# A 16-layer selective scan on eight cores: four products of zeros a step, the split's remainder in PSUM, and a new order of calls

## The chip, the cores and the metric

The kernel runs as one program on the 8 cores of one Trainium2 chip. Each core holds 4 of the 32 images (144 tokens of 192 channels) and works alone; nothing is exchanged. The time is device microseconds of the slowest core.

## The reference, cut to what matters

The reference is a small vision tower: patch embedding, then attention and feed-forward blocks, then 16 layers of a selective scan (Mamba), a last mixture of experts, and the residual sums between them. The change lies in the 16 scan layers alone:

```python
def selective_scan(u, dt, A, Bm, Cm, Dp):
    def step(h, inp):
        u_t, dt_t, B_t, C_t = inp
        dA = jnp.exp(dt_t[:, :, None] * A)
        h = dA * h + (dt_t * u_t)[:, :, None] * B_t[:, None, :]
        y = jnp.einsum('bin,bn->bi', h, C_t)
        return (h, y)
    ...
def mamba_layer(x, p):
    h = rmsnorm(x, nw)
    u, z = jnp.split(jnp.einsum('blh,ch->blc', h, in_w), 2, axis=-1)
    u = jax.nn.silu(causal_conv(u, cw, cb))
    proj = jnp.einsum('bli,ci->blc', u, xp_w)      # dt_r (48), B (16), C (16)
    dt = jax.nn.softplus(jnp.einsum('blr,ir->bli', dt_r, dtw) + dtb)
    y = selective_scan(u, dt, -jnp.exp(a_log), Bm, Cm, dp) * jax.nn.silu(z)
    return x + jnp.einsum('bli,hi->blh', y, ow)
```

There are 36 tokens an image, 384 inner channels (three tiles of 128 partitions) and 16 states.

## The kernel before, in words

`l3_mamba` (L1300) cuts the core's 144 tokens into two groups of 72 (two images each). A **step** is one group in one layer, so there are 32 steps (`STEPS`), and step s + 2 needs the result of step s. The order of the work is written out by hand: each engine has its own loop over steps with a list of calls (GpSimd from L1853, TensorE from L1869, ScalarE from L1898, VectorE from L1925), and each call waits on semaphores counted per step. An engine runs its list strictly in order, so a call that waits holds everything behind it on its engine.

The 16 states go as 8 **units** of two. For each unit:
- `drive` (L1742, VectorE) multiplies dt·u with the row of B for the two states, 128x432, into one of two PSUM banks;
- the decays exp(dt·A) come from ScalarE, for units 0 to 3 as 24 small instructions (`decays`, L1695), for units 4 to 7 as one (`unit_decays`, L1725) on exponents that GpSimd makes (`exponents`, L1712);
- `scan` (L1761, VectorE) runs the recurrence over the 36 tokens, 128x432;
- `read_pool` (L1752, GpSimd) multiplies the states with the row of C in SBUF;
- `sum_y` (L1787, TensorE) adds the two states into the bank of y, as two products with the identity; a product of float32 shows as two records in the trace.

The rows of B and C are spread over all partitions by TensorE: `fill` (L1664), six times a step, with a picking matrix times `m_parts`. `m_parts` is the float32 projection cut into three bfloat16 parts on VectorE by `split` (L1600): a cast to `first`, the remainder `rest` = made - `first`, a cast of it to `second`, and the last part. ScalarE copies half of the fills to SBUF for GpSimd (`copy_rows`, L1685). Even fills serve VectorE's drives, odd ones these copies; two fills share a bank with the ones before them, so fill 0 of a step waits for the third copy of the step before, fill 2 for the first copy, and fills 3 and 5 for the drives of units 2 and 5.

Beside that each step prepares the next one: `square`, `mean`, `root` (norm), `u_proj`, `scale_u`, `taps` (convolution, 12 small VectorE instructions), `clip_u`, `exp_u`, `silu_u` (three ScalarE exponentials between two VectorE instructions), `low_proj`, `copy_low`, `bc_proj`, `dt_proj`, `exp_dt`, `series_dt`, `soften`, `dt_u`, and for the gate z_proj, `clip_z`, `exp_z`, `silu_z`. `gate` (L1797, VectorE) takes y when all 8 sums are in; behind it `skip_y` and `out_proj` (TensorE) and `add_out` (L1819, VectorE) close the step.

The lines that the steps below touch:

```python
dve.tensor_copy(second[:, :], rest[:, :]).then_inc(sem["split3"], 1)                      # L1611
dve.tensor_tensor(dtu[:, s % 2, :, :], dt[:, s % 2, :, :], u_of(s), ALU.mult)             # L1661
elif s or f:
    pe.wait_ge(sem["rows_copied"], (s * FILLS + f) // 2)                                  # L1676
```

Of the kernel before, what the change touches and what calls it, by code (L numbers as in the profile page):

```python
# [87 lines left out]
def build(nc, a, out):  # L88
# [8 lines left out]
    def sb(stack, name, shape, dt=F32):  # L97
        return stack.enter_context(nc.sbuf_tensor(name, shape, dt))

    with ctx:  # L100
# [1199 lines left out]
        def l3_mamba():  # L1300
# [15 lines left out]
            with ExitStack() as st:  # L1316
# [10 lines left out]
                low = sb(st, "m_low", [DR + 1, W])  # L1327
                first = sb(st, "m_first", [3 * BCR, W], BF16)
                rest = sb(st, "m_rest", [3 * BCR, W])
# [15 lines left out]
                names = ("cleared", "norm_got", "pick_got", "picked", "a_exped", "a_set", "squared", "ms_made", "logged", "rstd_made", "normed",  # L1345
# [70 lines left out]
                def mean_of():  # L1416
                    return ps[:, OUT_BANK, KC * W:(KC + 1) * W]

# [78 lines left out]
                def taps(dve, s):  # L1497
                    if not there(s):
                        return
                    if s:  # L1500
                        dve.wait_ge(sem["split2"], s)
# [97 lines left out]

                def split(dve, s):  # L1600
# [8 lines left out]
                    dve.scalar_tensor_tensor(rest[:, :], first[:, :], rest_of[:, 0:1], made, ALU.mult, ALU.add).then_inc(sem["split2"], 1)  # L1609
                    dve.wait_ge(sem["split2"], s + 1)  # L1610
                    dve.tensor_copy(second[:, :], rest[:, :]).then_inc(sem["split3"], 1)  # L1611
# [3 lines left out]
                    dve.scalar_tensor_tensor(parts[:, s % 2, :], second[:, :], rest_of[:, 1:2], rest[:, :], ALU.mult,  # L1615
                                             ALU.add).then_inc(sem["split4"], 1)

# [222 lines left out]
                with nc.Block() as block:  # L1840
# [7 lines left out]
                    @block.gpsimd  # L1848
                    def _(pool):
                        starts = decay[:, :, :, :, :].rearrange("p s n j (b t) -> p (s n j b) t", t=N)[:, :, 0:1]  # L1850
                        pool.memset(starts, 0.0)
                        pool.memset(low[:, :], 1.0).then_inc(sem["cleared"], 1)
                        for s in range(-3, STEPS):  # L1853
                            read_pool(pool, s + 2, 3)
                            read_pool(pool, s + 2, 4)
                            exponents(pool, s + 2, 6)
                            exponents(pool, s + 2, 7)
                            read_pool(pool, s + 2, 5)
                            read_pool(pool, s + 2, 6)
                            read_pool(pool, s + 2, 7)  # L1860
                            exponents(pool, s + 3, 4)
                            read_pool(pool, s + 3, 0)
                            read_pool(pool, s + 3, 1)
                            exponents(pool, s + 3, 5)
                            read_pool(pool, s + 3, 2)

                    @block.tensor
                    def _(pe):
                        for s in range(-1, STEPS + 1):  # L1869
# [19 lines left out]
                            dt_proj(pe, s + 1)  # L1889
                            fill(pe, s + 1, 0)  # L1890
# [3 lines left out]
                    def _(act):  # L1894
# [3 lines left out]
                        for s in range(0, STEPS + 1):  # L1898
                            copy_rows(act, s - 1, 0)
                            decays(act, s - 1, 2)  # L1900
                            decays(act, s - 1, 3)
                            decays(act, s - 1, 4)
                            decays(act, s - 1, 5)
                            decays(act, s - 1, 6)
                            unit_decays(act, s - 1, 4)
                            decays(act, s - 1, 7)
                            square(act, s)
                            copy_rows(act, s - 1, 1)
                            root(act, s)
                            unit_decays(act, s - 1, 5)  # L1910
                            fold_norm_next(act, s)
                            exp_u(act, s)
                            unit_decays(act, s - 1, 6)
                            set_a_next(act, s)
                            copy_low(act, s)
                            unit_decays(act, s - 1, 7)
                            copy_rows(act, s - 1, 2)
                            exp_dt(act, s)
                            exp_z(act, s)
                            decays(act, s, 0)  # L1920
                            decays(act, s, 1)

                    @block.vector
                    def _(dve):
                        for s in range(-1, STEPS + 1):  # L1925
                            add_out(dve, s - 1)
                            drive(dve, s, 4)
                            scan(dve, s, 3)
                            scan(dve, s, 4)
                            drive(dve, s, 5)  # L1930
# [4 lines left out]
                            drive(dve, s, 6)  # L1935
                            scan(dve, s, 5)
                            silu_u(dve, s + 1)
                            drive(dve, s, 7)
                            scan(dve, s, 6)
                            split(dve, s + 1)  # L1940
                            clip_z(dve, s + 1)
                            series_dt(dve, s + 1)
                            soften(dve, s + 1)
                            scan(dve, s, 7)
                            dt_u(dve, s + 1)
                            silu_z(dve, s + 1)
                            drive(dve, s + 1, 0)
                            drive(dve, s + 1, 1)
                            scan(dve, s + 1, 0)
# [216 lines left out]
```

## Time and profile before

| | us |
|---|---|
| median of 3 runs | 979.54 (976.87 to 980.93) |
| the profiled execution, its own time | 984.49 |
| its span, slowest core (core 1) | 982.7 |
| the eight cores' spans | 966.8 to 982.7 |
| `add_out` of the first and of the last step, from the span's start | 314.2 and 946.8 |
| VectorE busy, whole span | 718.2 (73%) |
| TensorE busy, whole span | 789.2 (80%) |

The profiled execution is 4.95 us above the median. The page cuts the span into 40 slices; the scan layers are the long even stretch from the twelfth slice to the last but two. Starts and durations below are microseconds from the span's start unless they say ns. "Idle before" is the time for which an engine stood still ahead of an instruction, with what released it. An engine's consecutive instructions overlap by some 0.08 us in these records where the second does not depend on the first, so what an instruction costs is read from start to start. The granted clock (PEclk) is 1.00 at 2.4 GHz and 0.50 at 1.2 GHz.

### The profile page before, as it was taken

Reading aid. Unit: us, or ns where it says so; the run is one execution under the profiler, and the core shown is the slowest. Engines: PE = TensorE matmul, PEld = TensorE weight load, DVE = VectorE, ACT = ScalarE, POOL = GpSimd, SP = SyncE. Lnnn points to the kernel's source line nnn. Section 1 sums busy time; section 2 is a strip of 40 time slices with the busy share of each in tenths; the row PEclk is TensorE's granted clock in tenths of the full one; section 3 lists DMA queues with packets and bytes.
Section 4 is the critical chain, followed back from the end, with each engine's and each line's share of the span. In section 5 each row is a group of like instructions: output and inputs, shape, how many; then the busy total and the mean of one; then the engine's idle time right before and its main releaser. Section 6 shows DMA issues by size and latency. Waiting matters only on the chain. (4 is left out here: it accounts for less than half of the span.)

```text
span 982.7 us, 16999 instructions; the slowest of 8 cores (966.8 to 982.7 us)
## 1 busy us (share of the span) xinstructions
PE 789.2 (80%) x5386; PEld 684.0 (70%) x5386; DVE 718.2 (73%) x1709; ACT 551.9 (56%) x1722; POOL 402.6 (41%) x409
## 2 busy tenths in 40 slices
PE   4865768767668888888888888888887888888866
PEld 3655657656667777777777777768776777777745
DVE  2353324231167899999999999998999989999931
ACT  3132231223455567776677766777667776677621
POOL 1000000010034455556555655565655656555630
PEclk7756857555657788788888888987889878888865
DMA  8203223300000111011110110201112011000010
GB/s 200 68 1 113 67 52 107 102 1 1 1 0 1 26 34 59 1 58 30 31 59 1 59 30 30 59 2 58 27 34 59 1 59 29 31 1 1 1 35 5
DMA packets 17841, 37.67 MB, mean 38 GB/s; under 512 B 4471, under 2 KB 11920, under 8 KB 17528
## 3 DMA queue, kind: packets, MB, share of 16 engines
q1 hardware_dynamic: 17752, 36.59, 13.4%
q8 instruction: 43, 0.70, 0.3%
q14 instruction: 46, 0.38, 0.1%
HBM read 36.47 MB, written 0.11 MB: 37 GB/s over the span
## 5 line engine op out<-in xcount | busy, mean ns | idle before, releaser
L1758 POOL TENSOR_TENSOR m_hid<-m_hid,m_rows 128x432 f32<-128x432 f32 x256 | 279.8, 1098 | 268.2 <-DVE m_hid L1771 216.4
L1792 PE MATMUL ps<-m_hid,ident 128*128 128x216 f32 x1024 | 307.6, 441 | 1.8 <-POOL m_hid L1758 1.7
L1771 DVE TENSOR_TENSOR_SCAN m_hid<-m_decay,ps 128x432 f32<-128x432 f32 x256 | 261.2, 1041 | 0.8 <-ACT m_decay L1707 0.6
L1792 PEld LDWEIGHTS ps<-m_hid,ident 128*128 128x128 f32 x1024 | 220.3, 239 | 7.0 <-POOL m_hid L1758 2.8
L1707 ACT ACTIVATE m_decay<-m_dt,m_a_neg 128x70 f32<-128x70 f32 x768 | 196.8, 340 | 0.0
L1749 DVE TENSOR_TENSOR ps<-m_dtu,ps 128x432 f32<-128x432 f32 x256 | 150.8, 601 | 1.1
L1720 POOL TENSOR_TENSOR m_exponent<-m_dt,m_a_neg 128x432 f32<-128x432 f32 x128 | 116.4, 919 | 18.4 <-DVE m_dt L1654 18.4
L1679 PE MATMUL ps<-m_parts,m_pick 96*128 96x72 bf16 x1024 | 81.2, 225 | 43.4 <-DVE m_parts L1615 35.3
L1679 PEld LDWEIGHTS ps<-m_parts,m_pick 96*128 96x128 bf16 x1024 | 68.5, 118 | 66.2 <-DVE m_parts L1615 39.7
L1526 ACT ACTIVATE m_eu<-m_eu 128x216 f32<-128x216 f32 x32 | 12.3, 383 | 108.5 <-DVE m_eu L1517 108.5
L1732 ACT ACTIVATE m_decay<-m_exponent 128x420 f32<-128x420 f32 x128 | 69.0, 539 | 4.1 <-POOL m_exponent L1720 4.0
L267 POOL MEMSET at_v<- 72x408 f32 x3 | 1.3, 434 | 150.2 <-POOLq L126 150.2
L1460 PEld LDWEIGHTS ps<-m_hn,m_w_in 96*128 96x128 f32 x384 | 49.3, 204 | 15.1 <-issue 15.0
L1506 DVE SCALAR_TENSOR_TENSOR ps<-m_us,m_w_mid,ps 128x70 f32<-128x70 f32 (+2 forms) x288 | 59.0, 282 | 0.0
L1460 PE MATMUL ps<-m_hn,m_w_in 96*128 96x72 f32 x384 | 52.5, 290 | 6.0 <-DVE m_hn L1439 6.0
L1784 PEld LDWEIGHTS ps<-m_u,m_diag_d 128*128 128x128 f32 x192 | 27.6, 217 | 38.6 <-issue 38.6
L1460 PE MATMUL ps<-xn,m_w_in 96*128 96x72 f32 x384 | 52.9, 291 | 0.0
L1784 PE MATMUL ps<-m_u,m_diag_d 128*128 128x72 f32 x192 | 31.7, 308 | 23.8 <-DVE m_yz L1804 23.8
L1460 PEld LDWEIGHTS ps<-xn,m_w_in 96*128 96x128 f32 x384 | 49.1, 205 | 0.0
L1692 ACT ACTIVATE m_rows<-ps 128x432 f32<-128x432 f32 (+1 forms) x96 | 45.1, 469 | 1.8 <-PE ps L1679 1.8
L1815 PE MATMUL ps<-m_yz,m_w_scan 128*96 128x72 f32 x384 | 44.5, 274 | 0.5 <-DVE m_yz L1804 0.5
L1815 PEld LDWEIGHTS ps<-m_yz,m_w_scan 128*96 128x96 f32 x384 | 41.7, 190 | 1.1 <-DVE m_yz L1804 1.1
(279 smaller groups left out, 1171.8 us busy)
## 6 DMA issues: line engine op xcount, KB each, us to landing
m_w_in<-in_m_w_in SPq DMA_DIRECT2D x16, 576.0 KB
m_w_scan<-in_m_w_scan SPq DMA_DIRECT2D x16, 313.5 KB
m_w_mid<-in_m_w_mid SPq DMA_DIRECT2D x16, 223.5 KB
m_diag_d<-in_m_diag_d SPq DMA_DIRECT2D x16, 192.0 KB
moe_w<-in_moe_w SPq DMA_DIRECT2D x2, 1344.0 KB, 10.7
f_w<-in_f_w SPq DMA_DIRECT2D x4, 576.0 KB, 7.3
m_w_dt<-in_m_w_dt SPq DMA_DIRECT2D x16, 73.5 KB
f_w<-in_f_w SPq DMA_DIRECT2D x2, 384.0 KB
```

The lines of the kernel that those rows point to most:

```text
L1460: last = pe.matmul(place, w_in[:, slot(s), k, first_col:first_col + 128], source[:, k, :], start=k == 0, stop=k == KC - 1)
L1506: dve.scalar_tensor_tensor(o, images(us[:, j, :])[:, :, :N - back], conv_w(s, j, 3 - back), o, ALU.mult, ALU.add).then_inc(sem["tapped"], 1)
L1679: last = pe.matmul(ps[:, row_bank(s, f), at * W:(at + 1) * W], pick[:, place, :], parts[:, s % 2, :], start=True, stop=True)
L1707: last = act.activation(images(decay[:, s % 2, n, j, :])[:, :, 1:], images(dt[:, s % 2, j, :])[:, :, 1:], ACT.Exp, scale=a_neg[:, slot(s), ...
L1720: engine.tensor_tensor(exponent_of(unit), every_state(dt[:, s % 2, :, :]), scales, ALU.mult).then_inc(sem["exponents_made"], 1)
L1732: act.activation(unit_of(decay, s, unit).rearrange(every_image, t=N)[:, :, 1:], exponent_of(unit).rearrange(every_image, t=N)[:, :, 1:], A ...
L1749: dve.tensor_tensor(driven(unit).rearrange("p (n j t) -> p n j t", n=STATES_PER_UNIT, j=JC), every_state(dtu[:, s % 2, :, :]), row_of_dve( ...
L1758: pool.tensor_tensor(mine, mine, spread(rows[:, s % 2, unit, :]), ALU.mult).then_inc(sem["pool_read"], 1)
L1771: dve.tensor_tensor_scan(unit_of(hid, s, unit).rearrange("p n j t -> p (n j t)"), unit_of(decay, s, unit).rearrange("p n j t -> p (n j t)" ...
L1784: pe.matmul(chunk(Y_BANK, j), diag_d[:, slot(s), j, :], u_of(s)[:, j, :], start=j == 0, stop=False, skip_group_check=True)
L1792: last = pe.matmul(ps[:, Y_BANK, :JW], ident[:, :], hid[:, s % 2, n, :, :].rearrange("p j t -> p (j t)"), start=False, stop=unit == SUM_OR ...
L1815: last = pe.matmul(ps[:CP, OUT_BANK, m * W:(m + 1) * W], w_scan[:, slot(s), j, ST + 1 + m * CP:ST + 1 + (m + 1) * CP], yz[:, j, :], start= ...
```

## The change

Four things are edited. (1) `rest`, the remainder in `split`, moves from SBUF to columns 288 to 359 of the bank of the convolution; `taps` of the next step therefore waits for the fourth instruction of `split` and not the second. (2) TensorE runs four more products a step (`warm`), the identity times a 128x216 buffer of zeros that GpSimd clears once, onto columns 216 to 431 of the bank of y, which nobody reads; they stand between `dt_proj` and fill 0 of the same step, and wait for nothing. (3) On VectorE `gate` goes ahead of `drive` 2, `add_out` ahead of `drive` 3, `drive` 5 behind `clip_u`, `drive` 6 behind `silu_u`, `clip_z` out of the split's neighbourhood to the place ahead of `scan` 5, and `silu_z` from behind `dt_u` to the place ahead of `drive` 7. (4) On ScalarE `exp_z` goes ahead of `copy_low`; `unit_decays` 7 and the third `copy_rows` go behind `exp_dt`; `unit_decays` 4 goes behind the second `copy_rows`; `fold_norm_next` and `set_a_next` move a few places. On GpSimd `exponents` 4, 5, 6 and 7 are spread between the reads. The loops of GpSimd, ScalarE and VectorE are also written from another starting point.

```diff
@@ buffers
+                still = sb(st, "m_still", [128, JW])
                 first = sb(st, "m_first", [3 * BCR, W], BF16)
-                rest = sb(st, "m_rest", [3 * BCR, W])
@@
+                def warm(pe, s, f):
+                    if not there(s):
+                        return
+                    pe.matmul(ps[:, Y_BANK, JW:2 * JW], ident[:, :], still[:, :], start=False, stop=False, skip_group_check=True)
@@ taps
                     if s:
-                        dve.wait_ge(sem["split2"], s)
+                        dve.wait_ge(sem["split4"], s)
@@ split
+                def rest_at():
+                    return ps[:3 * BCR, CONV_BANK, JW + W:JW + 2 * W]
...
-                    dve.scalar_tensor_tensor(rest[:, :], first[:, :], rest_of[:, 0:1], made, ALU.mult, ALU.add).then_inc(sem["split2"], 1)
+                    dve.scalar_tensor_tensor(rest_at(), first[:, :], rest_of[:, 0:1], made, ALU.mult, ALU.add).then_inc(sem["split2"], 1)
                     dve.wait_ge(sem["split2"], s + 1)
-                    dve.tensor_copy(second[:, :], rest[:, :]).then_inc(sem["split3"], 1)
+                    dve.tensor_copy(second[:, :], rest_at()).then_inc(sem["split3"], 1)
...
-                    dve.scalar_tensor_tensor(parts[:, s % 2, :], second[:, :], rest_of[:, 1:2], rest[:, :], ALU.mult,
+                    dve.scalar_tensor_tensor(parts[:, s % 2, :], second[:, :], rest_of[:, 1:2], rest_at(), ALU.mult,
                                              ALU.add).then_inc(sem["split4"], 1)
@@ gpsimd
+                        pool.memset(still[:, :], 0.0).then_inc(sem["stilled"], 1)
...
-                        for s in range(-3, STEPS):
+                        for s in range(-2, STEPS):
+                            read_pool(pool, s + 1, 7)
+                            read_pool(pool, s + 2, 0)
+                            exponents(pool, s + 2, 4)
+                            read_pool(pool, s + 2, 1)
+                            exponents(pool, s + 2, 5)
+                            read_pool(pool, s + 2, 2)
                             read_pool(pool, s + 2, 3)
+                            exponents(pool, s + 2, 6)
                             read_pool(pool, s + 2, 4)
-                            exponents(pool, s + 2, 6)
+                            read_pool(pool, s + 2, 5)
                             exponents(pool, s + 2, 7)
-                            read_pool(pool, s + 2, 5)
                             read_pool(pool, s + 2, 6)
-                            read_pool(pool, s + 2, 7)
-                            exponents(pool, s + 3, 4)
-                            read_pool(pool, s + 3, 0)
-                            read_pool(pool, s + 3, 1)
-                            exponents(pool, s + 3, 5)
-                            read_pool(pool, s + 3, 2)
@@ tensor
+                        pe.wait_ge(sem["stilled"], 1)
                         for s in range(-1, STEPS + 1):
...
                             dt_proj(pe, s + 1)
+                            warm(pe, s, 0)
+                            warm(pe, s, 1)
+                            warm(pe, s, 2)
+                            warm(pe, s, 3)
                             fill(pe, s + 1, 0)
                             sum_y(pe, s, 5)
@@ scalar
+                        for s in range(-1, STEPS + 1):
+                            fold_norm_next(act, s)
                             unit_decays(act, s - 1, 5)
+                            set_a_next(act, s + 1)
+                            unit_decays(act, s - 1, 6)
                             exp_u(act, s)
+                            exp_z(act, s)
                             copy_low(act, s)
+                            exp_dt(act, s)
                             unit_decays(act, s - 1, 7)
                             copy_rows(act, s - 1, 2)
                             decays(act, s, 0)
                             decays(act, s, 1)
+                            copy_rows(act, s, 0)
+                            decays(act, s, 2)
+                            decays(act, s, 3)
+                            decays(act, s, 4)
+                            decays(act, s, 5)
+                            decays(act, s, 6)
+                            decays(act, s, 7)
+                            square(act, s + 1)
+                            copy_rows(act, s, 1)
+                            unit_decays(act, s, 4)
+                            root(act, s + 1)
@@ vector
                         for s in range(-1, STEPS + 1):
+                            scan(dve, s - 1, 6)
+                            split(dve, s)
+                            series_dt(dve, s)
+                            soften(dve, s)
+                            scan(dve, s - 1, 7)
+                            dt_u(dve, s)
+                            drive(dve, s, 0)
+                            drive(dve, s, 1)
+                            scan(dve, s, 0)
+                            gate(dve, s - 1)
+                            drive(dve, s, 2)
+                            scan(dve, s, 1)
+                            scan(dve, s, 2)
                             add_out(dve, s - 1)
+                            drive(dve, s, 3)
                             drive(dve, s, 4)
                             scan(dve, s, 3)
                             scan(dve, s, 4)
                             scale_u(dve, s + 1)
                             scale_x(dve, s + 1)
                             taps(dve, s + 1)
                             clip_u(dve, s + 1)
+                            drive(dve, s, 5)
+                            clip_z(dve, s + 1)
                             scan(dve, s, 5)
                             silu_u(dve, s + 1)
+                            drive(dve, s, 6)
+                            silu_z(dve, s + 1)
                             drive(dve, s, 7)
```

## Rows read from the trace of the kernel before

**Rows 1.** The page: VectorE's busy time in 40 equal slices, in tenths.
```profile
DVE  2353324231167899999999999998999989999931
```
**Rows 2.** L1823 (`add_out`): ns min/median/max, first and last start.
```profile
L1823 DVE TENSOR_TENSOR xn<-xn,ps x32: 289/290/301, 314.2 to 946.8; 96x144 f32<-96x144 f32 x32
```
**Rows 3.** What VectorE waited for, 314.2 to 946.8: us in total, times, longest.
```profile
DVE m_yz L1804 <- PE ps L1792: 13.2, 21, 3.3
DVE xn L1823 <- PE ps L1815: 6.8, 6, 1.2
DVE m_us L1491 <- PE ps L1460: 4.2, 5, 2.3
```
**Rows 4.** Timeline of VectorE over one step: start, us, instruction [idle before].
```profile
573.40 0.35 DVE L1550 TENSOR_TENSOR m_u<-m_eu,ps 128x216 f32<-128x216 f32 x1
573.67 0.60 DVE L1749 TENSOR_TENSOR ps<-m_dtu,ps 128x432 f32<-128x432 f32 x1
574.18 1.05 DVE L1771 TENSOR_TENSOR_SCAN m_hid<-m_decay,ps 128x432 f32<-128x432 f32 x1
575.14 0.20 DVE L1607 CAST m_first<-ps 96x72 bf16<-96x72 f32 x1
575.38 0.28 DVE L1609 SCALAR_TENSOR_TENSOR m_rest<-m_first,m_rest_of,ps 96x72 f32<-96x72 bf16 x1
575.70 0.91 DVE L1611 CAST m_second<-m_rest 96x72 bf16<-96x72 f32 x1
576.64 0.29 DVE L1615 SCALAR_TENSOR_TENSOR m_parts<-m_second,m_rest_of,m_rest 96x72 bf16<-96x72 bf16 x1
...
578.27 1.04 DVE L1771 TENSOR_TENSOR_SCAN m_hid<-m_decay,ps 128x432 f32<-128x432 f32 x1
579.23 0.36 DVE L1661 TENSOR_TENSOR m_dtu<-m_dt,m_u 128x216 f32<-128x216 f32 x1
...
583.07 0.38 DVE L1804 TENSOR_TENSOR m_yz<-m_zs,ps 128x216 f32<-128x216 f32 x1 [0.55 <-PE ps L1792]
...
588.90 0.37 DVE L1491 TENSOR_TENSOR m_us<-ps,m_rs 128x216 f32<-128x216 f32 x1
...
595.57 0.20 DVE L1607 CAST m_first<-ps 96x72 bf16<-96x72 f32 x1
```
**Rows 5.** L1611 and L1607, the two casts of the split: ns min/median/max.
```profile
L1611 DVE CAST m_second<-m_rest x32: 194/900/1141, 279.7 to 922.3; 96x72 bf16<-96x72 f32 x32
L1607 DVE CAST m_first<-ps x32: 200/202/229, 279.1 to 921.8; 96x72 bf16<-96x72 f32 x32
```
**Rows 6.** Timeline of GpSimd, the same step.
```profile
575.46 1.10 POOL L1758 TENSOR_TENSOR m_hid<-m_hid,m_rows 128x432 f32<-128x432 f32 x1 [0.73 <-ACT m_rows L1692]
579.46 1.10 POOL L1758 TENSOR_TENSOR m_hid<-m_hid,m_rows 128x432 f32<-128x432 f32 x1 [2.90 <-DVE m_hid L1771]
```
**Rows 7.** Timeline of TensorE, the same step.
```profile
574.97 0.89 PE L1587 MATMUL ps<-m_low,m_w_dt 49*128 49x72 f32 x6
576.99 0.54 PE L1679 MATMUL ps<-m_parts,m_pick 96*128 96x72 bf16 x6 [1.13 <-DVE m_parts L1615]
...
581.24 1.79 PE L1792 MATMUL ps<-m_hid,ident 128*128 128x216 f32 x4
...
585.50 0.97 PE L1792 MATMUL ps<-m_hid,ident 128*128 128x216 f32 x4
...
587.15 1.53 PE L1460 MATMUL ps<-xn,m_w_in 96*128 96x72 f32 x12
```
**Rows 8.** Two stretches of that step: us, busy of each engine, granted clock, DMA.
```profile
576.45:583.04 6.59, 6.04 (x30) 4.85 (x30) 5.93 (x13) 6.49 (x25) 3.11 (x4) 0.51 0.01 2
583.04:596.70 13.66, 11.90 (x98) 10.56 (x98) 13.53 (x32) 9.02 (x28) 8.93 (x10) 0.99 0.34 105
```
**Rows 9.** Timeline of ScalarE, the same step.
```profile
574.99 0.39 ACT L1692 ACTIVATE m_rows<-ps 128x288 f32<-128x288 f32 x1
...
576.69 0.35 ACT L1634 ACTIVATE ps<-m_ed 128x216 f32<-128x216 f32 x1
```

More of the change, by code:

```diff
@@ L1344, in l3_mamba @@
                 weights = [S(f"m_weights_{i}") for i in range(SLOTS)]
-                names = ("cleared", "norm_got", "pick_got", "picked", "a_exped", "a_set", "squared", "ms_made", "logged", "rstd_made", "normed",
+                names = ("cleared", "stilled", "norm_got", "pick_got", "picked", "a_exped", "a_set", "squared", "ms_made", "logged", "rstd_made", "normed",
                          "folded", "rstd_placed", "u_made", "u_scaled", "tapped", "u_clipped", "u_steps", "u_exped", "u_ready", "z_made", "z_clipped", "z_steps", "z_exped", "z_ready", "low_made", "low_copied", "bc_made",
@@ L1897, in _ @@
                         set_a(act, 0)
[L1898 to L1909, printed above, removed]
+                        for s in range(-1, STEPS + 1):
+                            fold_norm_next(act, s)
                             unit_decays(act, s - 1, 5)
-                            fold_norm_next(act, s)
+                            set_a_next(act, s + 1)
+                            unit_decays(act, s - 1, 6)
                             exp_u(act, s)
-                            unit_decays(act, s - 1, 6)
-                            set_a_next(act, s)
+                            exp_z(act, s)
                             copy_low(act, s)
+                            exp_dt(act, s)
                             unit_decays(act, s - 1, 7)
                             copy_rows(act, s - 1, 2)
-                            exp_dt(act, s)
-                            exp_z(act, s)
                             decays(act, s, 0)
                             decays(act, s, 1)
+                            copy_rows(act, s, 0)
[9 more added lines that the diff above has]
+                            root(act, s + 1)
                     @block.vector
@@ L1929, in _ @@
                             scan(dve, s, 4)
-                            drive(dve, s, 5)
                             scale_u(dve, s + 1)
@@ L1934, in _ @@
                             clip_u(dve, s + 1)
-                            drive(dve, s, 6)
+                            drive(dve, s, 5)
+                            clip_z(dve, s + 1)
                             scan(dve, s, 5)
                             silu_u(dve, s + 1)
+                            drive(dve, s, 6)
+                            silu_z(dve, s + 1)
                             drive(dve, s, 7)
[L1939 to L1949, printed above, removed]
-                            drive(dve, s + 1, 2)
-                            gate(dve, s)
-                            scan(dve, s + 1, 1)
-                            scan(dve, s + 1, 2)
-                            drive(dve, s + 1, 3)
             with ExitStack() as st:
```

## The prediction

> **What bounds it now.** I read the page first. In the scan layers VectorE is busy for 90% or more of nearly every slice [rows 1]. The start of the first and last `add_out` gives the size of the matter: 632.6 us for 31 steps, 20.4 us a step [rows 2]; all else in the span (350 us) is not touched by the change. What VectorE waited for in that stretch is the third view: 13.2 us for y ahead of `gate`, 6.8 us for `out_proj` ahead of `add_out`, 4.2 us for `u_proj` ahead of `scale_u`, all three released by TensorE [rows 3]. That is 24.2 us in all, under 4% of the stretch. So VectorE's own list of instructions sets the step, and only what shortens that list, or takes those waits away, can count.
>
> One step of VectorE, from one first cast of the split to the next, is 575.14 to 595.57, 20.43 us, with a single wait of 0.55 us in it, at `gate` [rows 4]: 19.88 us of work. Two things in it stand out. The second cast takes 0.91 us where the first, of the same 96x72 elements, takes 0.20 us; over all 32 steps the second has a median of 900 ns and a least value of 194 ns, the first stays between 200 and 229 [rows 5]. The cast ends at 576.61, just behind GpSimd's read at 576.56, which began before it [rows 6]: the SBUF-to-SBUF cast is held until GpSimd is done. And the wait at `gate` stems from TensorE: three fills and three sums run without a pause from 576.99 to 583.03, 6.04 us [rows 7], at a granted clock of 0.51, while behind them it is 0.99 [rows 8]. Two products of a sum take 1.79 us in the first stretch and 0.97 us in the second [rows 7]. The fall comes after TensorE stood still for 1.13 us between `dt_proj` and fill 0, where it waits for the split [rows 7].
>
> **The change, part by part.**
>
> *The remainder in PSUM.* The cast then reads PSUM, as the first cast does: 0.20 us in place of 0.90 [rows 5]. Writing the remainder to PSUM instead of SBUF, and reading it in the split's last instruction: priced at nothing, since VectorE's instructions here already mix both memories and the remainder's instruction, with a PSUM input, takes 0.28 us against 0.29 us for the last one with none [rows 4]; bounds -0.05 to +0.05 a step. Gain 0.70 us x 32 = 22.4 us (bounds 0, if the cast is held from PSUM too, and 22.6, at the least value of 194 ns). The later signal for `taps` costs nothing: the split has ended a whole half step before `taps`.
>
> *Four products of zeros.* One is half a sum of a unit: 0.48 us at the full clock, 0.90 us at the low one [rows 7], so 1.9 or 3.6 us a step. What hides them is the hole that TensorE has anyway between `dt_proj` and fill 0. To see its length I lay out the new list from the start of `scan` 6 (time 0). The end of `silu_u` lies ahead of that by `drive` 6, `silu_z` and `drive` 7 (0.51 [rows 4], some 0.3, 0.51) less an overlap of 0.08, so at -1.25. In the trace `silu_u` ends at 573.75 [rows 4] and `dt_proj` at 575.86 [rows 7], 2.11 later: `dt_proj` ends at 0.86. The exponential that `series_dt` needs ends at 577.04 [rows 9], 3.29 behind `silu_u`: at 2.04. ScalarE then has a logarithm, `unit_decays` 7 and the third `copy_rows` (0.39 us [rows 9]) to do, some 1.05 us for the three, so that copy, for which fill 0 waits, is done at about 3.1. The hole is 0.86 to 3.1, 2.2 us; 1.9 us fit, 3.6 us don't, and then fill 0 is 1.3 us late. I take the full clock: the low stretch begins behind a hole [rows 7, 8] which is now filled with products of the shape (128x128 by 128x216) that TensorE runs at 0.99. What speaks against it is that no trace here shows what products of zeros do to the clock. Cost 0, bounds -0.6 and +2.5 us a step (the low end: a wait of 0.55 us gone; the high end under the rivals).
>
> *The waits that go.* With the clock up, the 24.2 us of [rows 3] are in play. Those of the first steps and of the last, where the pipeline fills and drains, will stay in part (the 3.3 us and the 2.3 us there are single waits). I take 20 us, 0.6 us a step; bounds 0 and 24.
>
> *The new order.* VectorE's instructions are the same, so what a move costs is a wait or a seam. An instruction that needs the one just ahead of it starts 0.04 us after its end, another 0.08 us before it [rows 4]: 0.12 us a seam. `gate` between `scan` 0 and `drive` 2 removes such a seam, `drive` 0 right behind `dt_u` adds one: 0. The rest are margins:
> - `series_dt`. The split now ends at about 2.05 in the count above (0.96 for `scan` 6, then 0.24, 0.32, 0.24, 0.29); the exponential comes at 2.04 plus the hand-over, and `clip_z`, which stood between them, is gone. Up to 0.1 us of wait.
> - `gate`. Its y needs GpSimd's read of unit 7 and the last sum. In the trace GpSimd starts 0.15 us behind the end of `scan` 7 (579.31) and takes 1.10 us [rows 4, 6], the sum 0.97 us [rows 7]: 2.2 us. VectorE has `dt_u` (0.40), two drives (1.02) and `scan` 0 (0.96) in that time, 2.4 us less 0.08. No wait at the full clock, 0.8 us at the low one. In front of that sum TensorE must have done fill 0, sum 5, fill 1, sum 6 and fill 2 from 3.1 on, and the read of unit 6, which now starts at 3.2 instead of beside the split, must be over (4.3): 6.6 against 6.5 for `gate`. Up to 0.1 us.
> - `scale_u`. From the end of `gate` (583.45) [rows 4] to the end of `u_proj` (588.68) [rows 7] at the full clock are 5.23 us; the trace has 5.45 us of VectorE's work between them [rows 4], the new list as much. 0 to 0.1 us.
> - `silu_z` needs six ScalarE instructions of 128x216, one behind the other, from the end of `clip_u`, at some 0.4 us each by the 0.35 us of [rows 9] and a hand-over: 2.4 us. VectorE has `drive` 5, `clip_z`, `scan` 5, `silu_u` and `drive` 6 ahead of it, 2.5 us. 0 to 0.1 us.
> The DMAs, SP's queue and the amount of work on ScalarE and GpSimd are unchanged; both have a quarter of the step or more free, and the clearing of the zeros is once. Sum of the new waits 0.3 us, x 32 = 9.6 us (bounds 0 and 0.9 a step).
>
> *One place where a rule bears on it.* `dt_u` reads two SBUF buffers, and in the new list it stands at about 4.1, inside GpSimd's read of unit 6 (3.2 to 4.3), where before GpSimd was idle. In the trace `dt_u` (579.23 to 579.59) overlaps the start of the next read at 579.46, and that read takes its usual 1.10 us [rows 4, 6], so no hold is seen and I put down 0. The Trainium skill's page "SBUF — State Buffer", section "Who interferes with whom", says that a VectorE instruction with two SBUF inputs contends with a GpSimd instruction that reads SBUF and that the later one blocks until the other is finished. By it the sum would be some 0.1 to 0.2 us a step worse, 3 to 6 us.
>
> *Sum.* -22.4 - 20 + 9.6 = -33 us. Against the profiled execution's own 984.5 us that gives 951.5; the median of the three runs lies 4.95 us below it, so 947 us there, a step of about 19.4 us.
>
> **The rivals.**
>
> *Margins run out* (the waits come back elsewhere). Four chains stand within 0.2 us of VectorE's list. If they cost 0.9 us a step, the gain is 22.4 + 20 - 29 = 13 us: 966 us. For it: the exponential of `exp_dt`, y and `u_proj` all end on the moment. Against: the old list shows just 0.55 us in a step whose TensorE ran half clock for a third of it.
>
> *The zeros don't hold the clock* (the slower case). Its place is the hole: the products then run partly at half clock, and the fall comes where it came before. With the 6.6 us of low clock of [rows 8] from about 1.5 on, the products end at 3.7, and the 6.04 us of fills and sums [rows 7] end at 9.0 instead of 6.6. `gate` now stands earlier in VectorE's list, at 6.5, and waits 2.5 us in place of 0.55. A step is 19.2 + 2.5 = 21.7 us, 1.3 more than before: +40 us, 1020 us. It decides from the point where the products are over 2.2 us long in most steps. Against it: a TensorE that is kept at work through the hole has no other pause there.
>
> *GpSimd goes first.* If `dt_u` is held not until the end of the read of unit 6 but, losing the turn, until that of unit 7, it is late by another 1.10 us [rows 6] in each step: 947 + 35 = 982 us, no change. For it: the cast was held for a whole read. Against: `dt_u` waits before the second read is released, and the row shows no hold at all. The Trainium skill's page "SBUF — State Buffer", in the section named above, states such blocking.
>
> *The cast stays slow.* If it is held from PSUM as well, its 22.4 us are missing: 969 us. Against it: the first cast from PSUM never takes over 229 ns [rows 5].
>
> **How the numbers follow.** Forecast 0.62, margins 0.20, clock 0.08, GpSimd first 0.06, slow cast 0.04. The likeliest is 947 us. Below it, all bounds at their good ends (no new wait, all 24 us gone) give 47 us less, 933, an end that I don't expect to be reached; 935 is the lower end. Above, the margins case and the slow cast reach to 970. Left out are the clock case and GpSimd first, and a little of the rest: under 2 in 10. A measurement of this kernel tells about 0.5% from no change, 4.9 us. Faster by more: forecast, margins and slow cast, 0.86. Within it: GpSimd first, 0.06. Slower: 0.08.
>
> **What would show it.** Right: L1611 at about 0.2 us in every step; the first sum behind the products at 0.97 and not 1.79 us for two products; a granted clock near 1 throughout the scan layers; `add_out` every 19.4 us; VectorE's waits for TensorE at `gate` and `add_out` near nothing, small new ones at `series_dt`. Wrong: L1661 over 0.4 us (held by GpSimd); `gate` waiting for over 1 us behind sums of 1.79 us (clock); a step over 20 us with a long wait at `series_dt`, `silu_z` or `scale_u` (margins).

## The result, and the profile after

The changed kernel takes 942.14 us (median of 4 runs, 939.89 to 942.72) against 978.89 us in the same series: a ratio of 0.962, interval 0.9594 to 0.9647. Forecast were 947 us, between 935 and 970. Its profiled execution has a span of 938.1 us on the slowest core.

The page of the kernel after, busy tenths of VectorE and the granted clock in 40 slices:

```profile
DVE  2362322523037999999999999999999999999931
PEclk8856866765656999999999999999999999999985
```

From the fourteenth slice to the last but two VectorE is at 90% or more in every slice, and the clock no longer dips. The mean over 540 us of steps, columns as in [rows 8], first after, then before:

```profile
340.00:880.00 540.00, 474.58 (x3800) 404.16 (x3798) 529.81 (x1229) 409.76 (x1339) 339.78 (x336) 1.00 0.11 33
```

```profile
340.00:880.00 540.00, 469.70 (x3391) 405.77 (x3388) 518.27 (x1166) 386.02 (x1259) 322.60 (x318) 0.84 0.12 35
```

The granted clock went from 0.84 to 1.00, that is to 2.4 GHz throughout. What VectorE waited for between 304 and 890 is a single row:

```profile
DVE ps L1515 <- issue: 0.3, 1, 0.3
```

Over the stretch that [rows 3] covers, from the first `add_out` to just ahead of the last, the kernel after has 4.0 us of waits in all, 2.5 of them at the last `gate`; of the 24.2 us for TensorE in [rows 3] these 2.5 are left.

One step of VectorE after (the split is L1615 to L1623, `series_dt` L1648, `dt_u` L1668, `gate` L1811, `add_out` L1830), the counterpart of [rows 4]:

```profile
560.58 0.28 DVE L1830 TENSOR_TENSOR xn<-xn,ps 96x144 f32<-96x144 f32 x1
...
568.91 0.35 DVE L1555 TENSOR_TENSOR m_u<-m_eu,ps 128x216 f32<-128x216 f32 x1
...
570.50 1.04 DVE L1778 TENSOR_TENSOR_SCAN m_hid<-m_decay,ps 128x432 f32<-128x432 f32 x1
571.47 0.20 DVE L1615 CAST m_first<-ps 96x72 bf16<-96x72 f32 x1
...
572.03 0.23 DVE L1619 CAST m_second<-ps 96x72 bf16<-96x72 f32 x1
572.30 0.28 DVE L1623 SCALAR_TENSOR_TENSOR m_parts<-m_second,m_rest_of,ps 96x72 bf16<-96x72 bf16 x1
572.59 0.39 DVE L1648 TENSOR_TENSOR ps<-ps,m_ed 128x216 f32<-128x216 f32 x1
...
574.69 0.36 DVE L1668 TENSOR_TENSOR m_dtu<-m_dt,m_u 128x216 f32<-128x216 f32 x1
575.18 1.13 DVE L1756 TENSOR_TENSOR ps<-m_dtu,ps 128x432 f32<-128x432 f32 x2
...
577.18 0.38 DVE L1811 TENSOR_TENSOR m_yz<-m_zs,ps 128x216 f32<-128x216 f32 x1
...
579.90 0.28 DVE L1830 TENSOR_TENSOR xn<-xn,ps 96x144 f32<-96x144 f32 x1
```

From `add_out` to `add_out` are 19.32 us, against 20.4. No row of the step has an idle time in brackets; the view prints one only above 0.15 us. The second cast takes 0.23 us where it took 0.91. The same stretch of TensorE (L1592 `dt_proj`, L1422 the products, L1686 fills, L1799 sums), the counterpart of [rows 7]:

```profile
570.48 0.89 PE L1592 MATMUL ps<-m_low,m_w_dt 49*128 49x72 f32 x6
571.30 1.73 PE L1422 MATMUL ps<-m_still,ident 128*128 128x216 f32 x8
573.74 0.35 PE L1686 MATMUL ps<-m_parts,m_pick 96*128 96x72 bf16 x6 [0.71 <-ACT m_rows L1699]
573.93 0.97 PE L1799 MATMUL ps<-m_hid,ident 128*128 128x216 f32 x4
...
576.17 0.97 PE L1799 MATMUL ps<-m_hid,ident 128*128 128x216 f32 x4
577.70 0.86 PE L1791 MATMUL ps<-m_u,m_diag_d 128*128 128x72 f32 x6 [0.56 <-DVE m_yz L1811]
```

The four products take 1.73 us of a hole of 2.44 us; fill 0 waits on for the third `copy_rows`, not for them. The sums behind are at 0.97 us where [rows 7] had 1.79. ScalarE's exponential for `series_dt`, the counterpart of [rows 9], ends at 572.55, 3.29 us after `silu_u`:

```profile
572.20 0.35 ACT L1641 ACTIVATE ps<-m_ed 128x216 f32<-128x216 f32 x1
```

`series_dt` (572.59) starts 0.03 us after that end, 32 to 34 ns in all 32 steps, and 0.01 us after the split's last instruction (572.58), which it does not need. Such an instruction otherwise starts 0.08 us ahead of that end, as `clip_z` and `series_dt` do in the kernel before, behind a split that ends at 576.93:

```profile
576.85 0.37 DVE L1523 TENSOR_SCALAR m_ez<-ps 128x216 f32<-128x216 f32 x1
577.14 0.38 DVE L1641 TENSOR_TENSOR ps<-ps,m_ed 128x216 f32<-128x216 f32 x1
```

So the exponential holds `series_dt` for some 0.09 us in every step, a wait too short to be printed.

GpSimd, the counterpart of [rows 6]: the reads of units 6 and 7 start only behind the split, since the copy that they need now comes after `exp_dt`.

```profile
570.20 0.92 POOL L1727 TENSOR_TENSOR m_exponent<-m_dt,m_a_neg 128x432 f32<-128x432 f32 x1
573.67 2.35 POOL L1765 TENSOR_TENSOR m_hid<-m_hid,m_rows 128x432 f32<-128x432 f32 x2 [2.56 <-ACT m_rows L1699]
```

That leaves a question which the result alone can't answer. GpSimd is idle from 571.1 to 573.7, and the cast stands at 572.03. It may be short because its input lies in PSUM, or because of the order alone.

### The profile page after: what moved, and what is told of

It reads as the page before. It is cut to its first block and busy times, and to the rows that moved or that the text cites. A ratio compares the mean times of both kernels' runs of the same rounds, so it can differ in the third digit from the quotient of the medians.

```text
span 938.1 us, 17513 instructions; the slowest of 8 cores (931.3 to 938.1 us)
## 1 busy us (share of the span) xinstructions
PE 756.2 (81%) x5642; PEld 646.5 (69%) x5642; DVE 697.9 (74%) x1709; ACT 553.7 (59%) x1722; POOL 400.9 (43%) x410
## 5 line engine op out<-in xcount | busy, mean ns | idle before, releaser
L1799 PE MATMUL ps<-m_hid,ident 128*128 128x216 f32 x1024 | 243.8, 366 | 2.3 <-POOL m_hid L1765 2.2
L1714 ACT ACTIVATE m_decay<-m_dt,m_a_neg 128x70 f32<-128x70 f32 x768 | 193.8, 340 | 8.7 <-DVE m_dt L1661 8.7
L1799 PEld LDWEIGHTS ps<-m_hid,ident 128*128 128x128 f32 x1024 | 175.7, 193 | 4.1 <-POOL m_hid L1765 3.8
L1686 PEld LDWEIGHTS ps<-m_parts,m_pick 96*128 96x128 bf16 x1024 | 50.4, 99 | 73.3 <-issue 70.4
L1686 PE MATMUL ps<-m_parts,m_pick 96*128 96x72 bf16 x1024 | 65.3, 197 | 41.6 <-ACT m_rows L1699 26.1
L1422 PE MATMUL ps<-m_still,ident 128*128 128x216 f32 x256 | 55.2, 359 | 0.0
L1422 PEld LDWEIGHTS ps<-m_still,ident 128*128 128x128 f32 x256 | 44.6, 189 | 2.3
L1791 PEld LDWEIGHTS ps<-m_u,m_diag_d 128*128 128x128 f32 x192 | 24.5, 195 | 27.0 <-issue 27.0
L1791 PE MATMUL ps<-m_u,m_diag_d 128*128 128x72 f32 x192 | 28.2, 284 | 17.5 <-DVE m_yz L1811 17.5
```

Source lines behind the costliest of these rows:

```text
L1422: pe.matmul(ps[:, Y_BANK, JW:2 * JW], ident[:, :], still[:, :], start=False, stop=False, skip_group_check=True)
L1686: last = pe.matmul(ps[:, row_bank(s, f), at * W:(at + 1) * W], pick[:, place, :], parts[:, s % 2, :], start=True, stop=True)
L1714: last = act.activation(images(decay[:, s % 2, n, j, :])[:, :, 1:], images(dt[:, s % 2, j, :])[:, :, 1:], ACT.Exp, scale=a_neg[:, slot(s), ...
L1791: pe.matmul(chunk(Y_BANK, j), diag_d[:, slot(s), j, :], u_of(s)[:, j, :], start=j == 0, stop=False, skip_group_check=True)
L1799: last = pe.matmul(ps[:, Y_BANK, :JW], ident[:, :], hid[:, s % 2, n, :, :].rearrange("p j t -> p (j t)"), start=False, stop=unit == SUM_OR ...
```

## The experiments

The change has three parts. All eight combinations of them are:

| remainder in PSUM | products | new order | us | ratio to before, interval |
|---|---|---|---|---|
| | | | 977.9 to 979.6 | 1 |
| yes | | | 1110.7 | 1.135 (1.129 to 1.141) |
| | yes | | 1033.7 | 1.056 (1.051 to 1.062) |
| yes | yes | | 1028.2 | 1.050 (1.048 to 1.053) |
| | | yes | 996.3 | 1.017 (1.013 to 1.022) |
| yes | | yes | 993.8 | 1.016 (1.012 to 1.019) |
| | yes | yes | 941.9 | 0.962 (0.961 to 0.964) |
| yes | yes | yes | 942.1 | 0.962 (0.959 to 0.965) |

Each part alone makes the kernel slower, the order by 1.7%, and the one that was to be worth 22 us most of all.

**The remainder in PSUM alone** (`psum_alone`).

```diff
-dve.scalar_tensor_tensor(rest[:, :], first[:, :], rest_of[:, 0:1], made, ...)
+dve.scalar_tensor_tensor(rest_at(), first[:, :], rest_of[:, 0:1], made, ...)
```

> The kernel before with one edit: the split's remainder in PSUM (and the later signal for the taps). Theory (each part pays by its own mechanism): the second cast of the split falls from 0.90 to about 0.2 us in every step, 0.7 us x 32 = 22 us, and the half clock with its waits at the gate stays: 957 us, a step of 19.7 us. Rival (the order pays, not the place of the remainder): the cast gets short as well, but the fills and sums at half clock now end too late for the shorter step, the wait at the gate grows from 0.55 to over 1 us and the gain is under 8 us: over 971 us.

Measured: 1110.7 us, 133 us slower. The theory fell, and of the rival only the bound of 971 us holds: the gate hardly waits (0.7 us in all). The cast did get short (227 to 229 ns). What VectorE waited for from 340 to 880, and TensorE from the end of one step into the next (L1459 the projections, L1794 sums):

```profile
DVE m_first L1609 <- PE ps L1594: 51.3, 16, 3.4
DVE m_us L1490 <- PE ps L1459: 36.9, 21, 2.3
DVE xn L1825 <- PE ps L1817: 24.4, 21, 1.2
DVE ps L1643 <- ACT ps L1636: 12.3, 22, 0.6
```

```profile
602.77 1.25 PE L1786 MATMUL ps<-m_u,m_diag_d 128*128 128x72 f32 x6 [1.24 <-DVE m_yz L1806]
603.81 2.13 PE L1817 MATMUL ps<-m_yz,m_w_scan 128*96 128x72 f32 x12
...
608.69 2.81 PE L1459 MATMUL ps<-xn,m_w_in 96*128 96x72 f32 x12
...
622.90 0.97 PE L1794 MATMUL ps<-m_hid,ident 128*128 128x216 f32 x4
...
626.90 0.49 PE L1681 MATMUL ps<-m_parts,m_pick 96*128 96x72 bf16 x6 [2.03 <-ACT m_rows L1694]
```

The sums behind the split can now run at the full clock (0.97 us). Then they end early, and TensorE stands still behind them, in one step 1.24 us ahead of `skip_y`, in the next 2.03 us ahead of fill 2. The granted clock is 0.50 from 603.1 to 620.1 and again from 627.0, right behind those holes. The low stretch lies over `out_proj`, `u_proj` (2.81 us for twelve, 1.53 in [rows 7]) and the next sums, for which VectorE waits. The mean clock from 340 to 880 is 0.67, against 0.84 before. The fourth row of waits, at `series_dt`, comes back below.

**The products alone, and with the remainder** (`products_alone`, `psum_and_products`). The four `warm` calls of the change, in the old order.

> The kernel before with one edit: the four products of zeros a step, in the same place. Theory: the granted clock stays at 1.00 through the scan layers, the waits of VectorE for y, out_proj and u_proj (20 us) go, the cast stays at 0.90 us: 960 us. The hole behind dt_proj is only 1.1 us long there and the products take 1.7 us, so fill 0 comes 0.6 us later, which the faster sums give back. Rival (the products need the new order's longer hole): fill 0 comes too late for the drive of unit 0, VectorE waits there, and the time stays within 5 us of 979.

> The kernel before with two of the three parts, the remainder in PSUM and the four products, in the old order of calls. Theory A (the products fill one hole of TensorE, but the old order has two more, 1.0 us ahead of fill 2 and 1.25 us ahead of skip_y, and the clock falls behind those): granted clock well under 0.95 in the scan layers, waits of VectorE at the first cast and at scale_u, 1010 to 1100 us. Theory B (the loss of the remainder alone and of the products alone each came from a hole that the other part fills): clock 1, 940 to 945 us.

Measured: 1033.7 and 1028.2 us. The theory for the first fell: the clock is at times 1.00 for several steps on end and at times falls in one step after another, 0.83 in the mean. Fill 0 and the drive behind it are in time, so its rival fell too. For the second theory A holds: clock 0.85, 24.1 us of waits at the first cast and 20.4 us at `scale_u`. TensorE's waits from 340 to 880, in us in total, times, longest, in `products_alone`, in the kernel after, and at the same two places in the kernel before:

```profile
PE ps L1790 <- DVE m_yz L1810: 30.1, 24, 1.3
PE ps L1685 <- ACT m_rows L1698: 24.5, 24, 1.2
PE ps L1574 <- DVE m_u L1556: 8.8, 14, 0.6
```

```profile
PE ps L1686 <- ACT m_rows L1699: 20.0, 28, 0.7
PE ps L1791 <- DVE m_yz L1811: 15.8, 28, 0.6
PE ps L1686 <- DVE ps L1756: 12.6, 28, 0.8
PE ps L1573 <- DVE m_u L1555: 9.1, 28, 0.3
```

```profile
PE ps L1784 <- DVE m_yz L1804: 18.4, 26, 1.3
PE ps L1679 <- ACT m_rows L1692: 1.2, 3, 0.5
```

With the hole behind `dt_proj` filled, the old order has two more, 1.0 us ahead of fill 2 and 1.25 us ahead of `skip_y`, which waits for `gate`. In the kernel before, with slow sums ahead of them, the first is hardly there (1.2 us in all) and the second is 0.7 us in the mean. The new order has none over 0.8 us. Theory A is that the clock falls behind those two. The trace of `products_alone` bears out the second of them: from 330 to 890 all 15 low stretches begin at a hole of 1.25 us ahead of `skip_y` or within 0.9 us behind it, and none at fill 2. The next experiment fills both.

**All three holes filled, in the old order** (`three_holes`, `three_holes_psum`).

```diff
 sum_y(pe, s - 1, 6)
+warm(pe, s, 4)
+warm(pe, s, 5)
 fill(pe, s, 2)
 sum_y(pe, s - 1, 7)
+warm_out(pe, s)      # waits for z_ready; 4 products of 144 columns onto out_proj's columns
 skip_y(pe, s)
```

> The kernel before, in its old order and with the remainder in SBUF, with the four products behind dt_proj, two more ahead of fill 2 and four of 144 columns ahead of skip_y, onto the bank that out_proj writes next (they change no value of the output). Theory A (holes of TensorE are all that the old order lacks): the clock stays at 1 from the first steps on, VectorE's waits go, the slow cast of 0.90 us stays, a step of 20.0 us, 958 to 966 us. Rival (the order does something else that the products alone lack): over 975 us.

> As three_holes, with the remainder in PSUM as well: the old order of calls, all three holes filled. Theory A: the clock stays at 1, the cast takes 0.23 us, a step of 19.3 to 19.4 us, 940 to 947 us, level with the kernel after; then the new order is worth no more than the holes that it closes. Rival (the shorter split exposes a wait for the exponential of exp_dt, which in the old order comes behind clip_z, or for y at the gate): a step of 19.8 us or more, 955 us or more.

Measured: 954.4 us (ratio 0.975, 0.974 to 0.977) and 954.2 us. The clock is 1.00 from 340 to 880 in both. So theory A holds for the clock: with all three holes filled the old order keeps it as well as the new one does (the two further fillings were not tried apart). But the cast, 0.90 us in the first and 0.23 us in the second, makes no difference; there the rival held. VectorE in the second (L1656 is `series_dt`):

```profile
600.54 0.23 DVE L1626 CAST m_second<-ps 96x72 bf16<-96x72 f32 x1
...
601.90 0.39 DVE L1656 TENSOR_TENSOR ps<-ps,m_ed 128x216 f32<-128x216 f32 x1 [0.52 <-ACT ps L1649]
```

```profile
601.52 0.35 ACT L1649 ACTIVATE ps<-m_ed 128x216 f32<-128x216 f32 x1
```

In the old order what the short cast saves is waited away at `series_dt`, for the exponential that ends at 601.87, 3.29 us after `silu_u`; `series_dt` starts 0.03 us behind it, as in the kernel after. The step is 19.79 us with the long cast (599.56 to 619.35) and 19.72 us with the short one (599.98 to 619.70). The new order has 0.8 us more work between `silu_u` and the split (`drive` 6 and `silu_z`) and 0.3 us less between the split and `series_dt` (`clip_z`), 0.5 us in the net, and of that wait 0.09 us are left: 19.32 us.

**The order alone, and all but the products** (`order_alone`, `no_products`).

> The kernel after without the products and with the remainder in SBUF: the new order of calls and nothing else. Theory: the clock falls behind dt_proj in most steps, sums take 1.79 us for two products, and the gate, which now stands earlier in VectorE's list, waits 2 to 2.5 us in place of 0.55: a step of 21 to 21.8 us, 995 to 1023 us. The cast is short, since GpSimd's read now comes after the split. Rival (the order alone holds the clock, since TensorE's other pauses got shorter): clock near 1, no wait at the gate, 942 to 946 us.

> The kernel after with one edit: the four products of zeros a step left out (they change no value of the output). Theory: as the order alone, a fall of the clock behind dt_proj, a wait of 2 to 2.5 us at the gate, 21 to 21.8 us a step, 995 to 1023 us, and the same as the order alone within 3 us, since the remainder's place does nothing in this order. Rival: the clock holds without them, 942 us.

Measured: 996.3 and 993.8 us, the first at the low end of what the theory gave and the second just under it. The clock is 0.90 in both, and the gate waits for sums at 1.79 us. In `no_products`, TensorE's hole with the sum behind it, and then VectorE's waits from 310 to 890:

```profile
616.67 0.52 PE L1686 MATMUL ps<-m_parts,m_pick 96*128 96x72 bf16 x6 [2.37 <-ACT m_rows L1699]
616.99 1.79 PE L1799 MATMUL ps<-m_hid,ident 128*128 128x216 f32 x4
```

```profile
DVE m_yz L1811 <- PE ps L1799: 42.6, 27, 2.5
```

That is 1.6 us a step, less than the 2 to 2.5 us of the theory: VectorE, at its shorter list, pays at the gate and nowhere else that this view shows. The cast in `order_alone`, from SBUF:

```profile
L1620 DVE CAST m_second<-m_rest x32: 193/194/195, 276.7 to 930.0; 96x72 bf16<-96x72 f32 x32
```

**All but the remainder** (`rest_sbuf`): the kernel after, with `rest` in SBUF.

> The kernel after with one edit: the split's remainder back in SBUF. First theory (the prediction's: the place of the remainder is worth 22 us): the second cast takes 0.9 us again, 962 us. Second theory (in the new order GpSimd's next read starts only after the split, so nothing holds the cast wherever its input lies): cast at 0.19 to 0.23 us, 941 to 943 us.

Measured: 941.9 us, the cast at 194 to 195 ns in every step. The second theory holds. In the new order the place of the remainder is worth nothing that can be measured; the cast is short since no GpSimd read stands beside it. The kernel before says the same: 31 of its 32 casts have such a read beside them and end 0.05 us after it does, and the one with none beside it takes 194 ns. That this cast, at 194 ns, is shorter than the 229 ns from PSUM gains nothing: `series_dt` still starts 0.03 us behind the exponential.

**Two products in place of four** (`two_products`).

> The kernel after with two products a step in place of four (no value of the output changes). Theory (TensorE must be kept at work through most of the 2.4 us behind dt_proj): the hole left is 1.6 us, the clock falls in many steps, the gate waits, 955 to 990 us. Rival (any work in the hole is enough): clock 1.00, 942 us.

Measured: 974.7 us (ratio 0.994, 0.991 to 0.997). The profiled execution, the fastest of the five at 967.8 us, has a clock of 0.93 and 30.9 us of waits at the gate in 19 waits; the hole left is 1.45 us, and the clock falls behind 18 of 28. Half the products keep about a third of what the four bring (993.8 without any, 942.1 with four).

**Other values in the products** (`not_zeros`): the buffer set to 0.37.

> The kernel after with the buffer of the four products set to 0.37 instead of 0 (the columns that they write are read by nobody, so the output is the same). Theory (it is the work that holds the clock, not what is in it): 941 to 943 us, clock 1.00. Rival (zeros run on a better clock or a faster product than other values): products over 0.45 us each or a clock below 1.00, over 945 us.

Measured: 941.3 us; a record of the products (two make a product) takes 346 ns in the median, as with zeros, and the clock is 1.00. Which of the two values is in them does not matter here.

**GpSimd's read away from `dt_u`** (`read_after_dtu`): `pool.wait_ge(sem["dtu_made"], s + 2)` ahead of the read of unit 6.

> The kernel after with GpSimd's read of unit 6 held until dt_u of the next step is done, so that the two no longer overlap. Theory (their overlap costs VectorE 0.1 us and GpSimd 0.2 us a step): drive 0 starts 0.04 us after the end of dt_u in place of 0.13, the two reads take 2.17 us in place of 2.35; but the reads are 1.4 us late, so the gate waits about 1.2 us, and the time is 970 to 985 us. Rival (the 0.13 us are a seam of their own): the distance of drive 0 stays 0.13 us, the time is the same as in the theory.

Measured: 984.5 us; the gate waits 1.2 us. As for the overlap, the rival held. `drive` 0 still starts 0.13 us after the end of `dt_u` (616.68):

```profile
616.32 0.36 DVE L1668 TENSOR_TENSOR m_dtu<-m_dt,m_u 128x216 f32<-128x216 f32 x1
616.81 1.13 DVE L1756 TENSOR_TENSOR ps<-m_dtu,ps 128x432 f32<-128x432 f32 x2
```

The 2.35 us of the two reads in the kernel after also have no contention in them: 1.10 us, a wait of 0.15 us for `scan` 7, and 1.10 us.

This run shows something else. Held for GpSimd, TensorE stands still ahead of the sum of unit 6 (L1801) in each step:

```profile
617.99 1.00 PE L1801 MATMUL ps<-m_hid,ident 128*128 128x216 f32 x4 [1.26 <-POOL m_hid L1767]
```

That is as long as the hole ahead of `skip_y` in `products_alone`, but the clock falls behind only two of 27 and is 0.99 in the mean. So the length of a hole does not decide by itself whether the clock falls.

**The gate's input moved** (`z_moved`).

```diff
-clip_z(dve, s + 1)          # ahead of scan 5
 ...
-silu_z(dve, s + 1)          # behind drive 6
+clip_z(dve, s + 1)
 ...
 dt_u(dve, s)
+silu_z(dve, s)
```

> The kernel after with the gate's input moved: clip_z behind drive 6 instead of ahead of scan 5, exp_z behind copy_low (ScalarE stands still there for 1.25 us), silu_z between dt_u and drive 0. Theory: drive 0 no longer follows at once the instruction that it needs, 0.13 us after its end; with silu_z between them each starts 0.08 us ahead of the other's end, 0.2 us a step, 6 us: 935 to 938 us. Rival (exp_z ends later than dt_proj and makes exp_dt and series_dt late by as much): a wait at series_dt of 0.2 us or more, 942 us or above.

Measured: 940.1 us (ratio 0.960, 0.958 to 0.962), which the intervals don't tell from the kernel after. The exponential came no later than before, so the rival fell. `drive` 0 follows `silu_z` as the theory said (614.46 to 614.74), but most of its 0.2 us a step was paid again at another place; the step is 19.26 us. `clip_z` had stood between `drive` 5 and `scan` 5; now the scan starts 0.09 us after the drive's end (607.34), where it had started 0.09 us ahead of `clip_z`'s end:

```profile
606.74 0.60 DVE L1756 TENSOR_TENSOR ps<-m_dtu,ps 128x432 f32<-128x432 f32 x1
607.43 1.05 DVE L1778 TENSOR_TENSOR_SCAN m_hid<-m_decay,ps 128x432 f32<-128x432 f32 x1
```

## Why the prediction was right, and where it was not

**The step.** Forecast about 19.4 us, measured 19.32. The layout held: the hole of TensorE was put at 0.86 to 3.1 us behind the start of `scan` 6 and lies at 0.80 to 3.24 (571.30 to 573.74, `scan` 6 at 570.50); 3.29 us from `silu_u` to the exponential came out to the hundredth.

**The products.** 1.9 us within a hole of 2.2; measured 1.73 in 2.44, at no cost, and the clock holds. This step was right, and `no_products` shows that it is needed: 52 us.

**The remainder in PSUM.** This step failed. It said that the cast is short because it "then reads PSUM", 22.4 us. The size of the shortening is right, 0.91 to 0.23 us, and in the old order PSUM does bring it (though not a faster kernel: 954.4 and 954.2 us with the holes filled). But in the new order the move of the third `copy_rows`, which the prediction followed for fill 0 and for `dt_u`, also takes GpSimd's read away from the split; the cast is short from SBUF too, at 194 ns, and the kernel is as fast, 941.9 us. The prediction itself says of the read of unit 6 that it "now starts at 3.2 instead of beside the split" and does not draw that for the cast. So it was luck that the 22.4 us were right as a size: another edit of the same change brought them.

**The waits that go.** 20 us were put down for those of [rows 3]; 24.2 us became 2.5, about as forecast. (The view behind [rows 3] has a further row that is not shown there, 2.7 us at the first cast in the first steps.)

**The sum.** It added two gains and a cost as if each stood alone. Singly the parts cost 133, 56 and 18 us, together they give 37. The layout of one step, with all the parts in it, held; the sum by terms would have been wrong for every smaller set of them. What couples them is the clock: a shorter split moves the low stretch onto work that VectorE waits for at once.

**The new waits.** 0.3 us a step were put down, and one of the four came: `series_dt` is held for some 0.09 us, within the 0.1 that it was given; `gate`, `scale_u` and `silu_z` start with the usual overlap of 0.08 us. The seam at `drive` 0 is 0.13 us after the end of `dt_u`, not 0.04, 0.09 us a step that were not counted. Together they make about 0.2 us a step in place of 0.3.

**The rivals.** The clock case was priced at 1020 us with a gate waiting 2.5 us; where it can be seen, without the products, the gate waits 1.6 us and the time is 994 us: right in kind, too dear, because the low stretch, taken as 6.6 us from before, is 3 to 4 us in most steps there. GpSimd going first did not occur: `dt_u` takes 355 to 383 ns in all 32 steps. The Trainium skill's page "SBUF — State Buffer", section "Who interferes with whom", states that a VectorE instruction with two SBUF inputs contends with a GpSimd instruction that reads SBUF. Here `dt_u` (574.69 to 575.05) overlaps the end of one read and the start of the next, by under 0.15 us each, and neither became longer. A long overlap stands in the first step of the kernel before, with an instruction of `exponents`:

```profile
283.04 0.38 DVE L1661 TENSOR_TENSOR m_dtu<-m_dt,m_u 128x216 f32<-128x216 f32 x1
283.09 1.11 POOL L1720 TENSOR_TENSOR m_exponent<-m_dt,m_a_neg 128x432 f32<-128x432 f32 x1 [18.35 <-DVE m_dt L1654]
```

`dt_u` is no longer than the first one of the kernel after, which has no GpSimd instruction beside it (383 ns), but GpSimd's takes 1.11 us where the median is 0.92. That fits the section, with GpSimd as the one held, but it is one case, and the 18 us for which GpSimd stood still ahead of it are not excluded as the reason. For the cast from SBUF the trace agrees with that section, which counts casts among what can contend: 900 ns beside a read, 194 ns without.

Not settled: what decides whether the clock falls behind a given hole. That filling the holes keeps it up is shown, in both orders. But by the traces, from 330 to 890, it fell behind all 26 holes of 2.37 us in `no_products`, 18 of 28 of 1.45 us in `two_products`, 15 of 25 of 1.25 us ahead of `skip_y` in `products_alone`, and two of 27 of about that length in `read_after_dtu`; in the kernel before, it fell in nearly every step behind a hole of only 1.13 us.

## What to carry to other kernels

Where TensorE's granted clock falls behind its pauses, count these holes over the whole step before filling one: a faster stretch opens new holes behind it, and the clock can fall over work that matters more. Which of them matter is read from where the low stretches begin, not from their length alone. Judge the parts of such a change together and undo them one at a time; a part that is slower alone can be needed, and one whose effect shows plainly in the rows can be worth nothing. Where an instruction gets short, ask which of the edits took its neighbour away. A wait shorter than the view prints shows in the distance from the end of what releases the instruction.

## What was not expected of the hardware

Shortening one VectorE cast by 0.67 us a step made the kernel 133 us slower, with TensorE's granted clock at 0.67 in place of 0.84. Products of zeros and of 0.37 take the same 346 ns a record and hold the clock alike. A pause of TensorE of 1.26 us a step left the clock at 0.99 in `read_after_dtu`, where one of 1.13 us in the kernel before went with a low clock in nearly every step. An instruction that needs the one ahead of it started 0.04 us after its end inside the split, 0.09 us for a scan behind its drive and 0.13 us for a drive behind `dt_u`.
